# Attention with 1x1 convolutions on eight cores: weights in one load on ScalarE's queue, x first on the sync queue, and a later first subtraction on GpSimd

## The diff under test

Both weight parts are loaded by one DMA from ScalarE's queue, and one semaphore stands for both. The sync queue starts with x. The identity is loaded after the sixth chunk of x instead of after the third. Between the second and third product of the first tile, 3 instead of 6 warming products (`multiply_ones`) run on TensorE. GpSimd's subtraction for chunk 0 waits until VectorE has done its three low steps of the weights.

```diff
--- before.py
+++ after.py
@@ -61,7 +61,7 @@
 
 
     WARM = 12
-    WARM_BETWEEN = 6
+    WARM_BETWEEN = 3
 
     S_RING = 3
     LO_AHEAD = 2
@@ -212,8 +212,7 @@
         end_turn_bank = [y_bank, m_bank[0]]
         end_y_bank = [s_bank[0:2], [s_bank[2], m_bank[1]]]
 
-        wa_landed = sem("wa_landed")
-        wb_landed = sem("wb_landed")
+        w_landed = sem("w_landed")
         bias_landed = sem("bias_landed")
         wd_landed = sem("wd_landed")
         ident_in = sem("ident_in")
@@ -380,10 +379,9 @@
                     sp.wait_ge(y_done, HALVES * c + h + 1)
                     sp.dma_start(y_view[:, h, cols(c)], y_sb[:, h, :]).then_inc(y_out, 16)
 
-            sp.dma_start(w_in[:, 0, :], w_parts[:, 0, :]).then_inc(wa_landed, 16)
             for j in range(CHUNKS):
                 load_x(j)
-                if j == 2:
+                if j == 5:
                     sp.dma_start(ident[:, :], identity).then_inc(ident_in, 16)
                 if j == 4:
                     sp.wait_ge(row_const_set, 1)
@@ -427,9 +425,12 @@
             pool.wait_ge(columns_set, 5)
 
 
+
             for j in range(CHUNKS):
                 pool.wait_ge(x_hi_done, 2 * j + 1)
-                if j >= 1:
+                if j == 0:
+                    pool.wait_ge(w_lo_done, 3)
+                else:
                     pool.wait_ge(xb_lo_done, j + 1)
                 nc.gpsimd.tensor_tensor(x_lo[:, j, 0, :], x_stage[:, j, 0, :], x_hi[:, j, 0, :], ALU.subtract)\
                     .then_inc(xa_lo_done, 1)
@@ -906,13 +907,13 @@
                     nc.scalar.activation(p_hi[:, g % P_RING, half_cols(a)], s, ACT.Exp, bias=P_SHIFT, scale=exp_scale)
                     nc.scalar.activation(s, s, ACT.Exp, bias=P_SHIFT, scale=exp_scale).then_inc(end_p_done, 1)
 
-            nc.scalar.dma_start(w_in[:, 1, :], w_parts[:, 1, :]).then_inc(wb_landed, 16)
+            nc.scalar.dma_start(w_in[:, 0:2, :], w_parts[:, 0:2, :]).then_inc(w_landed, 16)
             nc.scalar.dma_start(w_in[R:RB, 2, :], w_parts[R:RB, 2, :]).then_inc(bias_landed, 16)
             act.wait_ge(columns_set, 1)
             nc.scalar.activation(warm[:, :], ones[:, 0:1], ACT.Exp)
-            act.wait_ge(wa_landed, 16)
+            act.wait_ge(w_landed, 16)
             nc.scalar.activation(wa_hi[:, :], wa_in, ACT.Copy).then_inc(w_hi_done, 1)
-            act.wait_ge(wb_landed, 16)
+            act.wait_ge(w_landed, 16)
             nc.scalar.activation(wb_mix[:, :], wb_in, ACT.Copy).then_inc(w_hi_done, 1)
             for j in range(CHUNKS):
                 for part in range(2):
@@ -1020,7 +1021,7 @@
                                         apply_absolute_value=True).then_inc(x_max_done, 1)
 
             def weight_bounds():
-                dve.wait_ge(wa_landed, 16)
+                dve.wait_ge(w_landed, 16)
                 dve.wait_ge(columns_set, 3)
                 nc.vector.tensor_reduce(stats[:, 1:2], w_in[:, 0:2, :], axis=AX.XY, op=ALU.max,
                                         apply_absolute_value=True).then_inc(stat_done, 1)
@@ -1115,7 +1116,7 @@
             nc.vector.memset(wb_bias[R:BIAS_LO, :].bitcast(F32), 0.0).then_inc(bias_rows, 1)
             dve.wait_ge(w_hi_done, 1)
             nc.vector.tensor_tensor(wa_lo[:, :], wa_in, wa_hi[:, :], ALU.subtract).then_inc(w_lo_done, 1)
-            dve.wait_ge(wb_landed, 16)
+            dve.wait_ge(w_landed, 16)
             dve.wait_ge(bias_rows, 1)
             nc.vector.tensor_copy(wb_bias[0:R, :], wb_in[0:R, :]).then_inc(bias_rows, 1)
             dve.wait_ge(bias_landed, 16)
```

## The computation

```python
# x: (8, 192, 64, 64), Wt: (288, 192), Wd: (192, 96); N = 4096 pixels
t = einsum('bchw,oc->bohw', x, Wt) + bt          # Q, V, K of 96 channels each
score = einsum('bcq,bck->bqk', Q, K) / sqrt(96)
index = softmax(score, axis=1)                   # over q
out = einsum('bcq,bqk->bck', V, index)
out = einsum('bchw,oc->bohw', out, Wd) + bd
return out + x
```

## Baseline

| | before |
|---|---|
| time, median of 3 runs | 429.64 us (429.37 to 429.78) |
| the profiled execution's own time | 428.82 us |
| its span on the slowest core | 427.3 us |
| TensorE matmul busy | 413.1 us (97%) |
| VectorE busy | 365.8 us (86%) |
| ScalarE busy | 318.9 us (75%) |
| GpSimd busy | 64.4 us (15%) |
| x loads: each, median from issue to landing | 256 KB, 7.9 us |
| weight loads: each, from issue to landing | 144 KB, 3.2 us (ScalarE's queue) and 3.4 us (sync queue) |

### One profiled run, no edit

How to read it: one execution, slowest core, us unless ns; L and a number is a source line. 1 busy time by engine, 2 the same in 40 slices (tenths; PEclk the granted TensorE clock), 3 DMA queues, 4 the chain that set the end, 5 groups by cost and what they waited for, 6 DMA issues and landing times.

```text
span 427.3 us, 10639 instructions; the slowest of 8 cores (425.8 to 427.3 us)
## 1 busy us (share of the span) xinstructions
PE 413.1 (97%) x3368; PEld 272.6 (64%) x3368; DVE 365.8 (86%) x625; ACT 318.9 (75%) x619; POOL 64.4 (15%) x69
## 2 busy tenths in 40 slices
PE   8989898999999999999999999999999999999995
PEld 7654555556666666666666666666666666766664
DVE  5959779999878999899989998899889999966655
ACT  3867797769877777777777677768777777788893
POOL 6523664332311010000000010001000100000000
PEclk9999999999999999999999999999999999999998
DMA  7801000000000010002000110001000200020201
GB/s 187 250 5 30 28 2 3 0 2 3 2 2 0 22 57 2 2 2 75 2 2 3 37 38 2 3 21 55 2 2 2 75 2 1 2 50 27 76 0 38
DMA packets 9732, 11.87 MB, mean 28 GB/s; under 512 B 3646, under 2 KB 4752, under 8 KB 9680
## 3 DMA queue, kind: packets, MB, share of 16 engines
q1 hardware_dynamic: 9492, 11.01, 9.1%
q10 hardware_dynamic: 188, 0.19, 0.2%
HBM read 7.81 MB, written 3.15 MB: 26 GB/s over the span
## 4 chain that ended last, share of the span: by engine, by line
PE 85%; DVE 5%; issue 3%; SPq 2%; DMA 2%; ACT 1%; POOL 0%; DVEq 0%; ACTq 0%; POOLq 0%
PE acc_bank L674 29%; PE s_bank L649 12%; PE s_bank L636 12%; PE m_bank L546 12%; PE s_bank L637 12%; DVE part_max L991 3%; DMA x_stage<-x_parts 2%; SPq L365 2%; PE y_bank L724 1%; PE y_bank L722 1%; PE y_bank L723 1%; PE y_bank L710 1%; DVE p_lo L1105 1%; ACT p_hi L890 0%; PE acc_bank L567 0%
## 5 line engine op out<-in xcount | busy, mean ns | idle before, releaser
L890 ACT ACTIVATE p_hi<-s_bank 128x512 f16<-128x512 f32 x255 | 151.5, 594 | 84.6 <-PE s_bank L649 84.6
L1105 DVE TENSOR_TENSOR p_lo<-s_bank,p_hi 128x512 f16<-128x512 f32 x247 | 169.3, 685 | 38.0 <-ACT s_bank L898 36.1
L991 DVE TENSOR_REDUCE part_max<-m_bank 128x1 f32<-128x512 f32 x256 | 172.4, 681 | 7.5 <-PE m_bank L546 7.1
L898 ACT ACTIVATE s_bank<-s_bank 128x512 f32<-128x512 f32 x247 | 147.5, 597 | 0.0
L674 PE MATMUL acc_bank<-v_ops,p_hi 128*128 128x193 f16 x1024 | 146.9, 246 | 0.2
L674 PE MATMUL acc_bank<-v_ops,p_lo 128*128 128x97 f16 x1024 | 140.8, 207 | 1.4 <-POOL p_lo L456 1.3
L674 PEld LDWEIGHTS acc_bank<-v_ops,p_lo 128*128 128x128 f16 x1024 | 98.7, 97 | 17.9 <-issue 6.5
L674 PEld LDWEIGHTS acc_bank<-v_ops,p_hi 128*128 128x128 f16 x1024 | 100.0, 98 | 14.3 <-issue 1.2
L546 PE MATMUL m_bank<-q_hi,k_hi 96*128 96x512 f16 x256 | 97.2, 380 | 4.9 <-DVE part_max L991 4.1
L649 PE MATMUL s_bank<-k_hi,q_hi 98*128 98x512 f16 x255 | 97.0, 380 | 0.0
L636 PE MATMUL s_bank<-k_lo,q_hi 96*128 96x512 f16 x255 | 96.7, 379 | 0.0
(11 more groups left out here) (167 smaller groups left out, 269.5 us busy)
## 6 DMA issues: line engine op xcount, KB each, us to landing
x_stage<-x_parts SPq DMA_DIRECT2D x16, 256.0 KB, 7.9
y_sb<-x SPq DMA_DIRECT2D x8, 384.0 KB, 3.5
y<-y_sb SPq DMA_DIRECT2D x14, 192.0 KB, 2.2
y<-y_sb SPq DMA_DIRECT2D x4, 96.0 KB, 1.9
k_hi<-max_rows SPq DMA_DIRECT2D x20, 1.0 KB, 2.0
k_hi<-k_hi SPq DMA_DIRECT2D x2, 96.0 KB, 2.2
w_in<-w_parts ACTq DMA_DIRECT2D x1, 144.0 KB, 3.2
w_in<-w_parts SPq DMA_DIRECT2D x1, 144.0 KB, 3.4
```

The source lines that it names most:

```text
L890: nc.scalar.activation(p_hi[:, g % P_RING, :], s, ACT.Exp, bias=P_SHIFT, scale=exp_scale)
L898: nc.scalar.activation(full, s, ACT.Exp, bias=P_SHIFT, scale=exp_scale).then_inc(p_done, 1)
L991: nc.vector.tensor_reduce(part_max[:, kt, qb:qb + 1], m_bank[number % M_RING][:, :], axis=AX.X, op=ALU.max).then_inc(max_taken, 1)
L1105: nc.vector.tensor_tensor(p_lo[:, g % P_RING, :], s_bank[g % S_RING][:, :], p_hi[:, g % P_RING, :], ALU.subtract).then_inc(p_lo_done, 1)
```

## Forecast, written ahead of the run

The prediction took the arrival of x to bound the first 25 us, with TensorE the limit afterwards. At most 0.4 us would reach the end: 429.64 less 0.2, about 429.4 us, between 428.6 and 430.2.

## Measured

New time over old: 1.0045, so close to no change.

The kernel took 431.26 us (median of 6 runs, 430.86 to 431.81) against 429.61 us before (6 runs); the ratio is 1.0045, 95% interval 1.0033 to 1.0057. It is slower by 0.45%, where no change was forecast.

The account below looks back on a forecast made before the run.

Parts of the forecast that it names:

- The transfers carry the same bytes ahead of the last piece of x: Loads in the first 25 us: same bytes precede x's last piece, so it lands only 0 to 0.4 us earlier.
- The arrival of x bounds the stage: First 25 us: waits run from x's transfer through ScalarE's last conversion at 22.30 to TensorE at 23.66.
- TensorE's idle time before 23.66 us holds a later start: TensorE's 0.92 us idle before 23.66: only a shift of conversions, first product and x steps exceeding it reaches the end.
- GpSimd's wait frees VectorE's one-row step, which alone takes about a third of 1.42 us: VectorE's weight steps: without GpSimd beside it, the step gains nearly 1 us, but VectorE's x steps have slack.
- The strongest way to a slower end: weights over 1 us later, about 430.6 us: Single weight load sharing engines with x lands over 1 us later, shifting later work: about 430.6 us; slower given 0.11.
- Fewer warming products give nothing: TensorE, first tile: fewer warming products lie before its waits, so they gain nothing.

## Afterwards

### Why the prediction was wrong

The forecast was 429.4 us, no change; measured were 431.26 us, +0.45%. The main cause is the load of the weights: as one 288 KB load on ScalarE's queue beside the stream of x it took 6.0 us to land on the slowest core, against 3.4 and 3.2 us for the two halves before. With this load alone changed the kernel took 430.89 us, 0.35% above the kernel before on the same chip; with it alone undone in the changed kernel 429.39 us, 0.01% below. And it is the company of x, not the size: the same single load issued ahead of x, on the sync queue, took 2.8 to 3.2 us, and the kernel 429.12 us. That run also changed the queue, but before the change a half on ScalarE's queue landed in 2.8 to 3.3 us, so the queue by itself is an unlikely cause.

- **The transfers carry the same bytes ahead of the last piece of x (the step that failed).** By this the forecast put the landing of the weights at nothing. It counts what stands ahead of the last piece of x, and is silent on what stands beside the first thing needed. Before, the two weight halves were issued first in both queues, at 1.06 us, and x only from 1.52; after, 256 KB loads of x ran from the first moment. On the slowest core ScalarE took the weights up at 7.16 us instead of 4.54, and TensorE's first product began at 8.60 instead of 6.59. The Trainium skill, page "DMA: Bandwidth & Descriptors", section "Issuing engines are not separate DMA queues", says that loads from different engines end up on the same 16 DMA engines and interleave there. The runs agree: 2.8 to 3.2 us ahead of x, 3.8 to 6.0 us beside it. x gained something for it: in the profile after, the last wait of ScalarE for x ended at 21.0 us, where two cores before waited until 22.2 and 22.3. But the three slow cores had their last such wait by 14.5 us and could not use it.
- **The arrival of x bounds the stage.** True for the core that was read, the slowest of the profile before, which waited for x until 22.30 us and began the transposition of the statistics at 27.20. On six of the eight cores before nothing waited for the last piece: there the transposition came 0.3 to 0.4 us behind VectorE's last maximum, at 25.6 to 26.7 us. The kernel's time hung on two different limits on different cores, and the one looked at was not the one that the change loaded.
- **TensorE's idle time before 23.66 us holds a later start.** It held little. At full clock 15.3 us of products stand between the first tile's fifth product and the transposition. Before, the fifth began at 9.5 to 10.6 us, which left 0.7 to 2.3 us of slack to each core's own transposition. After, it began at 12.03 us on the slowest core, so 27.3 us at best, hardly above the 27.2 of before; all slack was gone. Then TensorE, idle 1.87 us ahead of its first product, ran at half its clock until 16.7 us, which added 2.2 us (29.52 instead of 27.3), undiluted. The forecast had no term for the clock at all.
- **Which of the two, lateness or clock.** In the profile of the changed kernel it is the clock: on the slowest core VectorE was ready at 26.96 us and TensorE 2.6 us later, 2.2 of them by the half clock, and a core that was back at full clock by its fifth product ended at 427.1 us although it took the weights up at 6.82. Where GpSimd does not wait, lateness alone costs something: with the load alone changed, VectorE's last maximum came last on all eight cores of the profiled execution, even on the two that had been at half clock, and the slowest span was 428.4 us against 427.3. But that execution was the fastest of its five (429.94 us); in the others the slowest core had a mean clock of 0.984 to 0.989 instead of 0.996, so a slower clock probably had a part there, which no trace shows. On TensorE itself each of the two alone is cheap. TensorE held back by extra warming products, with the weights early and the clock full, cost 0.16% (0.06 to 0.25). TensorE at half clock through its first products, with the weights early, cost 0.09% (-0.01 to 0.19), which may be nothing. Warming that kept the clock full from 8 to 18 us while the weights stayed late won nothing (431.71 us): there the slowest core of the profile was held at 0.81 of the clock from 18 us on, with no slack to take it up, and the four cores at full clock there were at 426.6 to 427.8 us. How the loss of the median run divides between lateness and clock is therefore not settled; that both start from the late weights is.
- **GpSimd's wait frees VectorE's one-row step, which alone takes about a third of 1.42 us.** Right in size: it took 0.45 us. It was one core's reading, though. On five of the eight cores before, the step had taken 0.45 to 0.46 us already, and on three of these the step before it had taken 1.5 us in its place. With early weights the wait brings nothing, as was said (429.39 us with the wait, the later identity and the fewer warming products all kept). With late weights it moves the loss: VectorE's first x step came 2.9 to 3.4 us after the weights instead of 3.9 to 4.3, but on the slowest core TensorE's fifth product waited 0.42 us for GpSimd, whose subtraction had waited for VectorE.
- **The strongest way to a slower end: weights over 1 us later, about 430.6 us.** This is what happened, 2.6 us later on the slowest core and 431.26 us. It was given a chance of 0.11 because the weights' landing was not worked out. As an estimate from the 2.8 to 3.4 us that the weights took ahead of x, 288 KB that share the engines with as much of x need up to about twice as long, near 6 us. The slowest cores came to that, the fastest to 3.8. Nor does the 430.6 us follow from the idle 0.92 us before 23.66, which would have swallowed nearly all of a delay of 1 us.
- **Fewer warming products give nothing.** They cost nothing with early weights: the kernel with them, the later identity and GpSimd's wait, but the two loads of before, had the time of before (429.39 us). With late weights they were not tried alone.

### What to carry to other kernels

When a small load that all engines wait for is moved beside a bulk stream, work out its own landing, not only the end of the stream: here 288 KB went from about 3 us to as much as 6.0. Read the slack on every core, since the slowest core of one profile may be bound by something else than the rest. And where TensorE stands in a wait ahead of a stretch in which it is the limit, price the slower clock that may follow as part of the wait: a late start and a half clock cost 0.16% and 0.09% alone, because the slack held most of each, and nothing held the second once the first had used it up.

### What the runs showed of the hardware

- After the change the four cores that stood idle 1.87 to 2.29 us ahead of the first product fell to a granted clock of 0.50 soon after it; core 2, idle 1.68 us, did not, nor did cores 1, 5 and 6, idle at most 0.74 us. The Trainium skill, page "TensorE: Matmul & The Clock Gate", section "Part 1: The HAM clock gate", describes the clock as gated by how busy the engine has lately been, with half rate as the state after idleness; the traces agree.
- Four cores of a die were held at 0.81 from about 18 to 34 us in some executions, with the other die at 1.00. On a core without slack it cost 1.2 us ahead of the transposition.
- In the kernel with early weights and no warming products ahead of the first tile, the granted clock column of core 6 reads 1.00 throughout, while its products are 0.42 us apart from about 10 to 15 us, the spacing of half clock. The spacing has to be looked at as well as the column:

```profile
8.00:10.00 2.00, 1.43 (x4) 0.67 (x4) 1.51 (x2) 1.02 (x2) 0.76 (x1) 1.00 0.93 202
10.00:12.00 2.00, 2.00 (x6) 1.35 (x5) 1.94 (x4) 1.26 (x2) 0.00 (x0) 1.00 0.98 310
12.00:14.00 2.00, 2.00 (x6) 1.31 (x5) 2.00 (x3) 1.87 (x3) 1.28 (x1) 1.00 1.03 341
```

- The same 288 KB load beside x landed at different times on cores running the same program: ScalarE took the weights up between 4.97 and 7.16 us. With the load ahead of x it was between 3.90 and 4.39 us.
